# The list of pairs by slot: 128 columns per product, tables compared four groups at a time

**Profile.** The page is one execution under the profiler, slowest core; times in us unless marked ns, Lnnn a source line. Parts: engine busy times, 40 slices in busy tenths (PEclk is TensorE's granted clock), DMA queues, the critical chain, the costliest instruction groups (busy, mean ns, idle before and its releaser), DMA issues. The chain is left out here.

```text
span 1113.1 us, 21527 instructions
## 1 busy us (share of the span) xinstructions
PE 922.0 (83%) x7153; PEld 753.3 (68%) x7154; DVE 767.8 (69%) x1992; ACT 633.9 (57%) x1447; POOL 274.5 (25%) x357
## 2 busy tenths in 40 slices
PE   4599999785663799999538798989999659999998
PEld 4477888764643799999526575675766437778785
DVE  6465766786478644444349878878788647889997
ACT  0154444364460055555328668868687648888885
POOL 2176000100002654444279888000000000000000
PEclk7799999986875599999859899999999789999999
DMA  9333000000002022222211010000000025554430
GB/s 358 113 117 123 5 0 1 1 1 1 0 1 76 5 63 62 61 61 62 81 45 58 25 30 25 1 1 1 2 1 1 1 50 120 115 108 96 94 85 19
DMA packets 34661, 57.64 MB, mean 52 GB/s; under 512 B 5234, under 2 KB 19970, under 8 KB 33432
## 3 DMA queue, kind: packets, MB, share of 16 engines
q1 hardware_dynamic: 30232, 47.72, 15.8%
q0 software_dynamic: 4352, 8.92, 3.4%
HBM read 47.58 MB, written 9.04 MB: 51 GB/s over the span
## 5 line engine op out<-in xcount | busy, mean ns | idle before, releaser
L2063 PE MATMUL psum<-ident,f_prob 128*128 128x128 f32 x576 | 94.0, 291 | 25.3 <-DVE f_probT L2168 11.6
L2255 ACT ACTIVATE f_prob<-psum,f_neg_max 128x128 f32<-128x128 f32 (+7 forms) x128 | 95.2, 745 | 19.2 <-DVE f_neg_max L2162 17.6
L2162 DVE TENSOR_REDUCE f_neg_max<-psum 128x1 f32<-128x128 f32 (+7 forms) x128 | 94.8, 746 | 15.8 <-PE psum L2049 14.5
L1747 ACT ACTIVATE e_hid<-psum,f_b 128x512 f32<-128x512 f32 x128 | 87.5, 691 | 30.0 <-PE psum L91 28.2
L1815 DVE TENSOR_TENSOR e_weighted<-e_hid,e_gate_all 128x512 f32<-128x512 f32 x128 | 87.4, 684 | 10.9 <-DMA e_gate_all<-gate_rows 10.9
L1559 DVE TENSOR_TENSOR e_hid<-e_gate,psum 128x342 f32<-128x342 f32 x72 | 36.8, 511 | 80.5 <-ACT e_gate L1519 77.7
L2063 PEld LDWEIGHTS psum<-ident,f_prob 128*128 128x128 f32 x576 | 65.3, 148 | 33.8 <-issue 16.6
L1432 POOL DMA_INDIRECT e_x_in<-x_rows,e_gather_from x72 | 68.1, 946 | 80.7 <-PE psum L1453 74.6
L1524 ACT COPY e_hidT<-psum 128x128 f32<-128x128 f32 (+1 forms) x216 | 42.7, 271 | 54.1 <-PE psum L1467 54.1
L1948 POOL DMA_INDIRECT f_y_in<-y_rows,pair_slot x64 | 63.1, 986 | 36.2 <-POOLq L1421 18.9
L2047 PE MATMUL psum<-f_k,f_q 128*128 128x512 f32 (+3 forms) x192 | 69.6, 421 | 1.1 <-ACT f_prob L2255 1.1
(11 more groups left out here) (395 smaller groups left out, 2605.7 us busy)
## 6 DMA issues: line engine op xcount, KB each, us to landing
e_gate_all<-gate_rows SPq DMA_DIRECT2D x16, 1024.0 KB, 11.3
y_rows<-e_y_out SPq DMA_DIRECT2D x72, 64.0 KB
conv_x<-in_x_conv SPq DMA_DIRECT2D x3, 1216.0 KB, 9.3
conv_taps<-in_taps SPq DMA_DIRECT2D x3, 1024.0 KB, 16.6
b_stage<-in_w SPq DMA_DIRECT2D x4, 684.0 KB, 4.0
resid<-in_x_tok SPq DMA_DIRECT2D x1, 2048.0 KB, 21.8
x_rows<-y SPq DMA_DIRECT2D x1, 2048.0 KB, 9.1
y<-in_f SPq DMA_DIRECT2D x2, 1024.0 KB, 4.8
```

What stands on the lines that cost most here:

```text
L1747: s.activation(hid[n % HID][:], ps[:, n % 4], ACT.Gelu, bias=k.f1_b[:, n:n + 1]).then_inc(hid_taken, 1)
L2063: mm = t.transpose(TR[:, place(n, kb)], prob[n % 4][:, kb * P:kb * P + P], k.ident[:])
L2162: v.tensor_reduce(neg_max[:, n:n + 1], sc(n), AX.X, ALU.max, negate=True).then_inc(max_ready, 1)
L2255: s.activation(prob[n % 4][:, 0:(n // HEADS + 1) * P], sc(n), ACT.Exp, bias=neg_max[:, n:n + 1], accum_out=total[:, n:n + 1]).then_inc(pro ...
```

**Timings so far.**

| what | value |
|---|---|
| median of the executions | 1115.25 us |
| profiled execution, its time | 1114.8 us |
| span of the profiled execution | 1113.1 us |
| mean granted clock of TensorE | 0.895 |
| busy: TensorE / VectorE / ScalarE / GpSimd | 83% / 69% / 57% / 25% |
| products of the list (L1332), first and last start | 355.5 and 382.6 us |
| the same, number in the trace | 128 (two for each f32 product) |
| first gather of the expert loop (L1432) | 385.36 us |

**Reference program.**

```python
flat = x.reshape(-1, C)                                   # 4096 tokens
probs = jax.nn.softmax(flat @ router_w.T, axis=-1)
topk_probs, topk_idx = jax.lax.top_k(probs, 2)
...
h = jax.nn.silu(h1) * h3                                  # of every expert
y = jnp.einsum('neh,ech->nec', h, w2)
out = jnp.einsum('ne,nec->nc', gates, y)
```

**Modification.** Each product now takes 128 columns of the block tables in place of 72: the 72 of its own group and 56 that follow it in the buffer (of the next group, or zeros behind the fourth). Only the first 72 columns of the result are read. VectorE compares the lane tables of four groups in one instruction (128x512) and the block tables of four groups in one (128x288); ScalarE multiplies each block table by the pairs' numbers (four instructions of 128x72), and GpSimd builds no tables. Lane tables now have two buffers of four groups, TensorE waits once for every four groups, and the release of buffers also comes once for four.

```diff
--- before.py
+++ after.py
@@ -1264,14 +1264,15 @@
             lane, block_of = sbo("lane", [P, GROUPS]), sbo("block_of", [P, GROUPS])
 
 
-            BATCH, DVE_BLOCKS, LANES = 4, 2, 4
-            lane_hot = [sbo(f"lane_hot{i}", [P, P]) for i in range(LANES)]
-            block_hot = [sbo(f"block_hot{i}", [P, BATCH, SLOTS]) for i in range(2)]
+            BATCH = 4
+            lane_hot = [sbo(f"lane_hot{i}", [P, BATCH, P]) for i in range(2)]
+            block_is = [sbo(f"block_is{i}", [P, BATCH, SLOTS]) for i in range(2)]
+            block_hot = [sbo(f"block_hot{i}", [P, BATCH * SLOTS + P - SLOTS]) for i in range(2)]
             pair, second = sbo("pair", [P, SLOTS]), sbo("second", [P, SLOTS])
             consts, masked, counted, counts_taken = sem("consts"), sem("masked"), sem("counted"), sem("counts_taken")
             spread, ranked, totalled, step = sem("spread"), sem("ranked"), sem("totalled"), sem("step")
-            hot, pool_hot, hot_used = sem("hot"), sem("pool_hot"), sem("hot_used")
-            RANK, COUNT, TOTAL, LIST = ps[:, 0], ps[0:GROUPS, 1, 0:E], ps[:, 2, 0:E], ps[:, 3, 0:SLOTS]
+            lanes_hot, blocks_known, blocks_hot, hot_used = sem("lanes_hot"), sem("blocks_known"), sem("blocks_hot"), sem("hot_used")
+            RANK, COUNT, TOTAL, LIST = ps[:, 0], ps[0:GROUPS, 1, 0:E], ps[:, 2, 0:E], ps[:, 3, 0:P]
             STEPS = 12
             loose = dict(allow_small_or_imprecise_dtypes=True)
 
@@ -1291,27 +1292,21 @@
                     g.iota(first_slot[:], [[P, SLOTS]], base=0, channel_multiplier=0, **loose).then_inc(consts, 1)
 
                     g.iota(pair_no[:], [[P, GROUPS]], base=P, channel_multiplier=1, **loose).then_inc(consts, 1)
-                    pool.wait_ge(consts, 7)
+                    for t in block_hot:
+                        g.memset(t[:, BATCH * SLOTS:], 0.0).then_inc(consts, 1)
+                    pool.wait_ge(consts, 9)
 
                     g.affine_select(before[:], before[:], [[1, P]], ALU.is_ge, 0.0, base=-1,
                                     channel_multiplier=-1).then_inc(consts, 1)
 
                     g.affine_select(before8[:], before8[:], [[1, E], [-1, E]], ALU.is_ge, 0.0, base=-1,
                                     channel_multiplier=0).then_inc(consts, 1)
-                    pool.wait_ge(step, STEPS)
-                    for n in range(GROUPS // BATCH):
-                        if n >= 2:
-                            pool.wait_ge(hot_used, (n - 1) * BATCH)
-                        for i in range(DVE_BLOCKS, BATCH):
-                            at = n * BATCH + i
-                            g.tensor_scalar(block_hot[n % 2][:, i], first_slot[:], block_of[:, at:at + 1],
-                                            pair_no[:, at:at + 1], ALU.is_equal, ALU.mult).then_inc(pool_hot, 1)
 
                 @block.tensor
                 def _(pe):
                     t = nc.tensor
                     r.tensor(pe)
-                    pe.wait_ge(consts, 9)
+                    pe.wait_ge(consts, 11)
                     pe.wait_ge(masked, 2)
 
                     for e in range(E):
@@ -1324,17 +1319,27 @@
                     t.matmul(RANK, ones[0:GROUPS], groups_before[:].rearrange("p g e -> p (g e)"), start=False,
                              stop=True).then_inc(ranked, 1)
 
-                    for g in range(GROUPS):
-                        n, j = divmod(g, BATCH)
-                        pe.wait_ge(hot, n * (BATCH + DVE_BLOCKS) + DVE_BLOCKS + j + 1)
-                        if j >= DVE_BLOCKS:
-                            pe.wait_ge(pool_hot, n * (BATCH - DVE_BLOCKS) + j - DVE_BLOCKS + 1)
-                        t.matmul(LIST, lane_hot[g % LANES][:], block_hot[n % 2][:, j], start=(g == 0),
-                                 stop=(g == GROUPS - 1)).then_inc(hot_used, 1)
+                    for n in range(GROUPS // BATCH):
+                        pe.wait_ge(lanes_hot, n + 1)
+                        pe.wait_ge(blocks_hot, n * BATCH + BATCH)
+                        for j in range(BATCH):
+                            g = n * BATCH + j
+                            mm = t.matmul(LIST, lane_hot[n % 2][:, j], block_hot[n % 2][:, j * SLOTS:j * SLOTS + P],
+                                          start=(g == 0), stop=(g == GROUPS - 1))
+                        mm.then_inc(hot_used, 1)
 
                 @block.scalar
                 def _(act):
                     r.scalar(act)
+                    act.wait_ge(consts, 11)
+                    for n in range(GROUPS // BATCH):
+                        act.wait_ge(blocks_known, n + 1)
+                        if n >= 2:
+                            act.wait_ge(hot_used, n - 1)
+                        for j in range(BATCH):
+                            g = n * BATCH + j
+                            nc.scalar.activation(block_hot[n % 2][:, j * SLOTS:j * SLOTS + SLOTS], block_is[n % 2][:, j],
+                                                 ACT.Copy, scale=pair_no[:, g:g + 1]).then_inc(blocks_hot, 1)
 
                 @block.vector
                 def _(dve):
@@ -1349,7 +1354,7 @@
                         dve.wait_ge(step, count)
 
                     r.vector(dve)
-                    dve.wait_ge(consts, 9)
+                    dve.wait_ge(consts, 11)
                     ids8 = k.expert_ids[:].unsqueeze(1).to_broadcast([P, TILES, E])
                     for c in range(2):
                         v.tensor_tensor(mask[:, c * TILES:c * TILES + TILES], ids8,
@@ -1381,25 +1386,26 @@
                     done(v.tensor_copy(lane[:], lane_int[:]))
                     done(v.tensor_tensor(block_of[:], slot[:], lane[:], ALU.subtract))
                     assert count == STEPS
-                    for g in range(GROUPS):
-                        n, j = divmod(g, BATCH)
-                        if j == 0:
-                            if n >= 2:
-                                dve.wait_ge(hot_used, (n - 1) * BATCH)
-                            for i in range(DVE_BLOCKS):
-                                v.tensor_scalar(block_hot[n % 2][:, i], first_slot[:], block_of[:, g + i:g + i + 1],
-                                                pair_no[:, g + i:g + i + 1], ALU.is_equal, ALU.mult).then_inc(hot, 1)
-                        if g >= LANES:
-                            dve.wait_ge(hot_used, g - LANES + 1)
-                        v.tensor_scalar(lane_hot[g % LANES][:], numbers[:], lane[:, g:g + 1], None, ALU.is_equal).then_inc(hot, 1)
+                    for n in range(GROUPS // BATCH):
+                        some = slice(n * BATCH, n * BATCH + BATCH)
+                        if n >= 2:
+                            dve.wait_ge(blocks_hot, (n - 1) * BATCH)
+                        v.tensor_tensor(block_is[n % 2][:], first_slot[:].unsqueeze(1).to_broadcast([P, BATCH, SLOTS]),
+                                        block_of[:, some].unsqueeze(2).to_broadcast([P, BATCH, SLOTS]),
+                                        ALU.is_equal).then_inc(blocks_known, 1)
+                        if n >= 2:
+                            dve.wait_ge(hot_used, n - 1)
+                        v.tensor_tensor(lane_hot[n % 2][:], numbers[:].unsqueeze(1).to_broadcast([P, BATCH, P]),
+                                        lane[:, some].unsqueeze(2).to_broadcast([P, BATCH, P]),
+                                        ALU.is_equal).then_inc(lanes_hot, 1)
 
                     done(v.tensor_tensor(passed[:], first_slot[0:1].unsqueeze(2).to_broadcast([1, SLOTS, E]),
                                          starts[0:1].unsqueeze(1).to_broadcast([1, SLOTS, E]), ALU.is_ge))
                     done(v.tensor_reduce(block_expert[:], passed[:], AX.X, ALU.add))
                     done(v.tensor_scalar(expert_of[:], block_expert[:], -1.0, None, ALU.add))
 
-                    dve.wait_ge(hot_used, GROUPS)
-                    done(v.tensor_scalar(pair[:], LIST, float(P), 0.0, ALU.subtract, ALU.max))
+                    dve.wait_ge(hot_used, GROUPS // BATCH)
+                    done(v.tensor_scalar(pair[:], LIST[:, 0:SLOTS], float(P), 0.0, ALU.subtract, ALU.max))
                     done(v.tensor_scalar(second[:], pair[:], float(B * N), float(B * N), ALU.is_ge, ALU.mult))
                     done(v.tensor_tensor(gather_from[:], pair[:], second[:], ALU.subtract))
```

**After the run.** Change in run time: -0.51%.

The change makes the kernel faster: 1108.76 us, the median of 11 executions (1107.2 to 1111.02), against 1115.03 us for the kernel before (11 executions beside it). The ratio is 0.9949, with a 95% interval of 0.9938 to 0.996, so 0.4 to 0.6% less, or 6.3 us by the medians. The profiled execution has a span of 1107.0 us, before 1113.1 us.

A forecast was written before the change was run, and what follows sets the result against it. TensorE at clock 0.50 was taken to bound the list stage; three batches at 1.7 us and 13 at 1.1 us make 19.4 us, plus 0.8 us later start, against 27.6 us: 7.4 us less, 1107.5 us, range 1103.5 to 1115.5 us.

The forecast's parts named there:

- The added columns are free: List products: 128 columns cost about 0.21 us per instruction at clock 0.50, what 72 cost; direct gain none.
- The clock rises some 5 us into the list: List stage: wider products raise TensorE's clock from 0.50 to 1.00; until then three batches at 1.7 us.
- VectorE becomes the bound at 1.1 us a batch: List stage after the clock rise: VectorE's table compares set the pace, 13 batches at 1.1 us.
- TensorE needs 0.85 us a batch: List products at clock 1.00: TensorE's time for a batch of four groups, from 0.106 us per instruction.
- ScalarE at 0.8 us a batch: List tables: ScalarE's four copies a batch at 0.2 us each.
- VectorE's own 1.1 us: List tables: VectorE's two compares a batch, 0.69 us for 128x512 and about 0.4 us for 128x288.
- The first product 0.8 us later: Start of the list: the first product waits for a whole batch and for ScalarE, about 0.8 us more.
- A clock still high at the expert loop: Expert loop, after the list: a clock still high there might add 1 us of gain.
- The other side, a clock that stays at 0.50 and 1117 us,: List stage: batches keep 1.7 us, extra costs of 2 us give 1117 us; chance of over 0.5% slower 0.04.

**Why the prediction was right, and where its sum missed.**

**The main cause.** The kernel got faster because products of 128 columns raised TensorE's granted clock from 0.50 (1.2 GHz) to 1.00 (2.4 GHz) in the middle of the list stage, and products of 72 columns did not. With the changed kernel taken back to 72 columns alone, the clock stayed at 0.50 and the time was that of the kernel before (1114.58 us, ratio 1.0004, interval 0.999 to 1.0018). With the kernel before taken to 128 columns alone, it took 1109.63 us (ratio 0.9963, interval 0.9949 to 0.9977). The new way of building the tables gives nothing alone. Beside the wide products it took another 2.6 us off the stage in the traces (27.6 to 25.0 us), because there the tables, not TensorE, set the pace; in the measured times this second part is not clear of the noise, as the intervals of the two ratios overlap (0.9949 to 0.9977 against 0.9938 to 0.996).

The forecast was 1107.5 us, a saving of 7.4 us. It came to 1108.76 us, with 6.0 us saved in the stage. The mechanism was right, and one term of the sum was too small.

**The added columns are free: right.** It was said that a 128-column product costs at the low clock what a 72-column one costs. TensorE ran 11 instructions in 2 us at clock 0.50 with either width.

**The clock rises some 5 us into the list: the rise came, and earlier.** It rose about 3.3 us after the first product, at 360.5 us. The part of the sum that used it, three batches at 1.7 us, or 5.1 us, measured 4.9 us for three batches. The earlier rise gave so little because behind it the third batch and the wait for the next tables still took 1.5 us (362.12 - 357.18 - 2 x 1.71 us). The Trainium skill (TensorE: Matmul & The Clock Gate, Part 1) says that activity releases the lower clock. At 128 columns the trace agrees. At 72 columns TensorE's records filled all of 365 to 370 us, and the clock stayed at 0.50 for 27 us: there the trace differs from the page, and the measurement decides.

**VectorE becomes the bound at 1.1 us a batch: this is the term that was mis-sized.** A batch took 1.22 to 1.23 us, and 13 of them 15.9 us where 14.3 us were summed. Against the forecast saving of 7.4 us stand 27.6 - 20.8 - 0.9 = 5.9 us from the products and their later start. The difference is that 1.6 us, and 0.1 us of start, less 0.2 us that the first three batches gave back. No engine was the bound. With two sets of buffers the stage ran in a loop: ScalarE refilled a freed set from 365.81 us on (1.09 us for four copies) and TensorE began on it at 367.05 us (0.15 us later). The results of its eight instructions were out after 1.13 us, as the row of the last batch at 376.89 us shows, and ScalarE began to refill at 368.27 us (0.09 us later). That makes 2.46 us, and two batches in that time. A third set of buffers opened the loop: a batch fell to 0.97 us, the stage from 25.0 to 21.1 us, and the kernel took 1104.75 us (ratio 0.9908, interval 0.9883 to 0.9933). The sum had priced each engine by itself and never walked around the loop. With the third set VectorE's pace was 0.97 us a batch, so its 1.1 us was not the bound, nor too small for its own work.

**TensorE needs 0.85 us a batch: slightly low.** It was priced at 0.106 us an instruction. With three sets and no pause it ran 59 in 7.38 us, about 0.12 us each, and close to 1 us a batch.

**ScalarE at 0.8 us a batch: too low.** It was priced from copies of 128 columns at 0.2 us each. These copies, which take their factor from memory for each partition, lasted 0.339 us alone and 7.46/30 = 0.249 us in a row. The Trainium skill (ScalarE: Activation LUTs, What ACT_TABLE_LOAD costs) gives 186 ns, plus 0.833 ns an element, plus about 93 ns for each per-partition pointer operand, and about 93 ns of overlap in a row: an estimate from that page of 0.339 and 0.246 us for 72 elements. The traces agree.

**VectorE's own 1.1 us: slightly high.** The two compares lasted 0.69 and 0.45 us, but overlap to 0.97 us when nothing holds them up.

**The first product 0.8 us later: right.** From the start of `block_of`, the last input of the tables, to the first product it took 2.05 us, before 1.13 us, so 0.9 us more.

**A clock still high at the expert loop: it was not.** The forecast had put up to 1 us on it, outside the sum. The gap behind the list was 4.8 us of idle TensorE. The clock fell in it, about 3 us after the last product (0.60 on average from 380 to 385 us, so that it fell at about 381 us, before the loop's first product at 382.9 us), and rose again in the loop. From the first gather to the first result copied out of PSUM it was 10.5 us, before 10.9 us, and 10.5 us also in the kernel with 72 columns, so this small gain isn't the clock's.

**The other side, a clock that stays at 0.50 and 1117 us,** did not come. Its mechanism is real: with 72 columns in the changed kernel the clock stays and a batch keeps its 1.71 us. Its 2 us of extra cost were too much: the stage grew by 0.7 us, and the time was 1114.58 us.

**What to carry to other kernels.**

A TensorE that looks busy throughout but has a granted clock of 0.50 is a lead: try to widen its products at no cost, even by columns that nobody reads (here from 72 to 128), and check in the rows that wide products cost the same at that clock. When an engine speeds up, the next bound is often the ring of buffers: add up refill, hand-over, use and release around it and divide by the number of sets, beside pricing each engine alone. Work moved off an engine that isn't the bound is worth nothing until the bound moves.

**What the runs showed of the hardware that was not expected.**

- Back-to-back f32 products of 72 columns held the clock at 0.50 for all of their 27 us in two kernels; with 128 columns it rose in three kernels, 3.3 to 4.3 us after the first product. In one of the three the added columns held only zeros. Widths between were not tried, and why 72 columns don't suffice is not shown.
- The f32 products cost one price at 0.50 with 72 and with 128 columns, about 0.21 us for each of the two instructions. What sets it was not tested.
- Two compares on VectorE overlapped by 0.17 us (0.69 + 0.45 against 0.97 us), and ScalarE's copies by 0.09 us (0.339 against 0.249 us): the duration of one instruction overstates what each costs in a row.
